# An LSTM followed by a routed FFN, with the FFN's input tiles turned by DMA from 16-bit parts instead of by TensorE from 32-bit rows

### What is the reference?

```python
# LSTM over the 128 steps, h0 = cond
a = x_t @ Wx + b + prev_h @ Wh                  # 4 gates of 128
i, f, o = sigmoid(a[:, :128]), sigmoid(a[:, 128:256]), sigmoid(a[:, 256:384])
g = tanh(a[:, 384:])
c = f * prev_c + i * g
h = o * tanh(c)                                 # hs: (32, 128, 128)

# FFN on the 4096 rows of hs
normed = hs * rsqrt(mean(hs ** 2) + 1e-8) * norm_weight
shared = relu(normed @ sw1 + sb1) @ sw2 + sb2
probs = sigmoid(normed @ router_w.T)            # 8 experts
scores, idx = top_k(probs, 2)
w = scores / (sum(scores) + 1e-6)
routed = sum of w * (relu(normed @ ew1[e] + eb1[e]) @ ew2[e] + eb2[e]) over the two experts
out = x + shared + routed
```

### Which lines change?

- `x_row` holds each row as two float16 parts, high and low. They are made once per group from `misc_ps`, the high part by ScalarE and the low one by VectorE, already scaled by `X_SCALE`.
- `x_sorted` holds the two parts (512 bytes a row, as before). For the shared FFN the rows of `x_row` are also saved to a new DRAM tensor `x_rows`.
- A quad is loaded by one DMA transpose, straight into the layout that `layer1` reads (`x_parts`, three slots). `turn`, `turn_ps`, `quad_hi` and `quad_lo` are gone, and the register load of the packed expert numbers stands at the head of the quad's first unit.
- The freed PSUM bank makes a third `z_ps`.
- The five zero fills of `x_sorted` move from the start to steps 24, 30, 36, 42 and 48; the scatters leave out the steps that precede a multiple of 4; the turn of the next `x` moves from step 2 to step 3 of each group, behind the counts; units start at other steps: `LOAD_STEPS` (3) behind the step in which their quad may be loaded.

```diff
...
 GIVEN = N + 1 + E
+LOAD_STEPS = 3
+ZERO_AT = [24, 30, 36, 42, 48]
...
     def __init__(self):
         self.compare, self.count, self.place = {}, {}, {}
         self.scatter = {}
-        quads = [Quad(max(GS * QU * (q + 1) + 2, W1_AT + 5), None, QU * q, QU) for q in range(G // QU)]
+        quads = [Quad(max(GS * QU * (q + 1) + 4, W1_AT + 4), None, QU * q, QU) for q in range(G // QU)]
         for c in range(NC):
             end = GS * (first_group(c) + CHUNKS[c])
             late = end >= T
             self.compare[c] = end + 2
-            self.count[c] = end + (5 if late else 7)
+            self.count[c] = end + (5 if late else 6)
+            at = self.count[c]
             for i in range(CHUNKS[c]):
-                self.scatter[first_group(c) + i] = self.count[c] + 1 + i
-            ready = self.count[c] + CHUNKS[c] + 3
+                at += 2 if (at + 1) % GS == 0 and at + 1 < T else 1
+                self.scatter[first_group(c) + i] = at
+            ready = at + 2
             quads += [Quad(ready, c, QU * q, min(QU, tiles(c) - QU * q)) for q in range(quads_in(c))]
         quads.sort(key=lambda q: (q.ready, q.chunk is not None, q.chunk or 0, q.first))
         self.quads = quads
-        free, last = 0, -2
-        self.unit_at, self.second_at, self.turn_at, self.out_at = {}, {}, {}, {}
+        free = 0
+        self.unit_at, self.second_at, self.out_at = {}, {}, {}
+        self.load, self.keep = {}, {}
         n = 0
         for i, q in enumerate(quads):
             q.i = i
-            q.turn = max(q.ready, free - 2, last + 2)
-            last = q.turn
-            self.turn_at[q.turn] = q
-            first = max(q.turn + 2, free)
+            first = max(q.ready, free)
             q.unit0 = n
             for j in range(q.units):
                 self.unit_at[first + j] = (q, j)
                 self.second_at[first + j + 1] = (q, j)
             n += q.units
-            free = first + q.units
+            q.first_at, free = first, first + q.units
             q.out = free + 1
             self.out_at[q.out] = q
+            begin = q.begin
+            if i >= XT_SLOTS:
+                begin = max(begin, quads[i - XT_SLOTS].first_at + quads[i - XT_SLOTS].units)
+            self.load.setdefault(begin, []).append(q)
         self.units = n
-        self.load = {}
         for i, q in enumerate([q for q in quads if not q.shared]):
             q.r = i
             q.word = sum(quads_in(c) for c in range(q.chunk)) + q.first // QU
-            before = [p for p in quads if not p.shared][i - XR_SLOTS] if i >= XR_SLOTS else None
...
 def turns_x(s):
     g = s // GS + 2
-    return g if s % GS == 2 and g < G else None
+    return g if s % GS == 3 and g < G else None
...
         for s in range(PLAN.end):
             if turns_rows(s) is not None:
                 self.order.append(("rows", turns_rows(s)))
-            if turns_x(s) is not None:
-                self.order.append(("x", turns_x(s)))
             for c in range(NC):
                 if PLAN.count[c] == s:
                     self.order.append(("counts", c))
+            if turns_x(s) is not None:
+                self.order.append(("x", turns_x(s)))
...
         h_a, h_b = sb("h_a", [128, T * N], F16), sb("h_b", [128, T * N], F16)
-        x_row = sb("x_row", [128, G, D])
...
 
-        x_in = [sb(f"x_in{i}", [128, QU, D]) for i in range(XR_SLOTS)]
-        x_hi = [sb(f"x_hi{i}", [128, QU * 128], F16) for i in range(2)]
-        x_lo = [sb(f"x_lo{i}", [128, QU * 128], F16) for i in range(2)]
+        x_parts = [sb(f"x_parts{i}", [128, 2, QU * 128], F16) for i in range(XT_SLOTS)]
...
-        turn_ps = ps("turn_ps")
         misc_ps = ps("misc_ps")
 
 
-        x_sorted = [nc.dram_tensor(f"x_sorted{i}", (tiles(i) * 128, D), F32, kind="Internal").ap() for i in range(NC)]
+        x_sorted = [nc.dram_tensor(f"x_sorted{i}", (tiles(i) * 128, 2 * D), F16, kind="Internal").ap() for i in range(NC)]
...
-            for c in range(NC):
-                sp.dma_start(x_sorted[c].rearrange("(u p) d -> p u d", p=128),
-                             zeros[:, :].unsqueeze(1).broadcast_to([128, tiles(c), D])).then_inc(s_zeroed[c], 16)
             load_x(5)
             load_x(6)
 
             for s in range(PLAN.end):
+                if s in ZERO_AT:
+                    c = ZERO_AT.index(s)
+                    sp.dma_start(x_sorted[c].rearrange("(u p) d -> p u d", p=128),
+                                 zeros[:, :].unsqueeze(1).broadcast_to([128, tiles(c), 2 * D])).then_inc(s_zeroed[c], 16)
                 if s in PLAN.out_at and not PLAN.out_at[s].shared:
                     q = PLAN.out_at[s]
                     sp.wait_ge(s_eo_read, q.i + 1)
                     g = PLAN.final[s]
                     sp.wait_ge(s_final, g + 1)
                     sp.dma_start(out[:, GS * g:GS * (g + 1), :].rearrange("n t d -> t n d"), x_all[:, g, :]).then_inc(s_out, 16)
+                if s in PLAN.keep:
+                    q = PLAN.keep[s]
+                    sp.wait_ge(s_misc_read, MISC.of("rows", q.first + q.units - 1) + 1)
+                    sp.dma_start(x_rows[q.first * 128:(q.first + q.units) * 128, :].rearrange("(u p) d -> p u d", p=128),
+                                 x_row[:, q.first:q.first + q.units, :, :].rearrange("p u k d -> p u (k d)")).then_inc(s_saved[q.s], 16)
                 for q in PLAN.load.get(s, []):
-                    sp.wait_ge(s_scatter[q.chunk], 32 * CHUNKS[q.chunk])
-                    if q.r >= XR_SLOTS:
-                        sp.wait_ge(s_turned, PLAN.routed[q.r - XR_SLOTS].i + 1)
+                    if q.shared:
+                        sp.wait_ge(s_saved[q.s], 16)
+                    else:
+                        sp.wait_ge(s_scatter[q.chunk], 32 * CHUNKS[q.chunk])
+                    if q.i >= XT_SLOTS:
+                        p = PLAN.quads[q.i - XT_SLOTS]
+                        sp.wait_ge(s_z, p.unit0 + p.units)
                     rows = slice(q.first * 128, (q.first + q.units) * 128)
-                    sp.dma_start(x_in[q.r % XR_SLOTS][:, 0:q.units, :],
-                                 x_sorted[q.chunk][rows, :].rearrange("(u p) d -> p u d", p=128)).then_inc(s_x_in[q.r % XR_SLOTS], 16)
+                    source = x_rows if q.shared else x_sorted[q.chunk]
+                    sp.dma_start_transpose(x_parts[q.i % XT_SLOTS][:, :, 0:q.units * 128], source[rows, :]).then_inc(s_parts[q.i % XT_SLOTS], 16)
             sp.wait_ge(s_out, 16 * G)
 
...
-            def quad_hi(q):
-                act.wait_ge(s_turned, q.i + 1)
-                nc.scalar.activation(x_hi[q.i % 2][:, 0:q.units * 128], turn_ps[:, 0:q.units * 128], ACT.Copy, scale=X_SCALE).then_inc(s_hi, 1)
+            nc.scalar.copy(x_t[1][:, :], z_ps[0][:, 0:128]).then_inc(s_xt01, 1)
 
...
                     act.wait_ge(s_c, s + 1)
                     nc.scalar.activation(tanh_c[:, :], gates[(s + 1) % 2][:, GATES, :], ACT.Tanh, scale=0.5).then_inc(s_tanh_c, 1)
-                if s - 1 in PLAN.turn_at:
-                    quad_hi(PLAN.turn_at[s - 1])
+                g = turns_rows(s - 1)
+                if g is not None:
+                    act.wait_ge(s_rms, g + 1)
+                    act.wait_ge(s_raw, g + 1)
+                    nc.scalar.mul(x_row[:, g, 0, :], misc_ps[:, 0:D], rms[:, g:g + 1]).then_inc(s_hi, 1)
                 if s in PLAN.unit_at:
                     relu(*PLAN.unit_at[s])
                 g = turns_rows(s - 1)
                 if g is not None:
-                    act.wait_ge(s_rms, g + 1)
-                    act.wait_ge(s_raw, g + 1)
-                    nc.scalar.mul(x_row[:, g, :], misc_ps[:, 0:D], rms[:, g:g + 1]).then_inc(s_misc_read, 1)
...
-            def quad_lo(q):
-                dve.wait_ge(s_hi, q.i + 1)
-                width = q.units * 128
-                nc.vector.scalar_tensor_tensor(x_lo[q.i % 2][:, 0:width], turn_ps[:, 0:width], X_SCALE, x_hi[q.i % 2][:, 0:width],
-                                               ALU.mult, ALU.subtract).then_inc(s_lo, 1)
...
                                             AX.X, ALU.add).then_inc(s_raw, 1)
                 prepare(s)
-                if s - 1 in PLAN.turn_at:
-                    quad_lo(PLAN.turn_at[s - 1])
+                g = turns_rows(s - 1)
+                if g is not None:
+                    dve.wait_ge(s_hi, g + 1)
+                    nc.vector.scalar_tensor_tensor(x_row[:, g, 1, :], misc_ps[:, 0:D], rms[:, g:g + 1], x_row[:, g, 0, :],
+                                                   ALU.mult, ALU.subtract).then_inc(s_misc_read, 1)
                 if s in PLAN.out_at:
...
 
             packed = {}
 
-            def turn(q):
-                source = x_row[:, q.first:q.first + q.units, :] if q.shared else x_in[q.r % XR_SLOTS]
-                wait(pe, s_lo, q.i)
-                if q.i == 0:
-                    pe.wait_ge(s_w1_unit, 1)
-                if q.shared:
```

(83 more changed lines are left out.)

### What does the profiler show before the change?

One profiled execution on the slowest core, in us unless ns is written; L12 is line 12 of the kernel. 1 busy time (PEld: TensorE's weight loads), 2 busy tenths in 40 slices (PEclk: granted clock), 3 DMA queues, 4 the chain that ended last, 5 costly groups with the idle time before them and its releaser, 6 DMA issues. The chain is left out here.

```text
span 489.4 us, 14518 instructions
## 1 busy us (share of the span) xinstructions
PE 418.2 (85%) x5001; PEld 367.2 (75%) x5001; DVE 251.5 (51%) x1138; ACT 222.5 (45%) x616; POOL 154.0 (31%) x246
## 2 busy tenths in 40 slices
PE   4666695695699999999999999999999799999950
PEld 3445594584489889999988999888879678888850
DVE  5676857775346654454786445644845143111331
ACT  2335765453355555555544555555543223333310
POOL 4001001107500064014721767300037772000751
PEclk9999986595579999999999999999999899999985
DMA  5579720001211113102311223220012333221241
GB/s 176 188 208 289 217 68 2 0 2 45 75 46 34 40 62 94 45 24 61 92 52 30 66 84 114 67 68 24 23 40 94 115 100 101 65 60 40 76 118 28
DMA packets 57948, 38.32 MB, mean 78 GB/s; under 512 B 3443, under 2 KB 54423, under 8 KB 57882
## 3 DMA queue, kind: packets, MB, share of 16 engines
q1 hardware_dynamic: 53498, 28.48, 20.0%
q0 software_dynamic: 4096, 8.40, 5.8%
q10 hardware_dynamic: 288, 0.52, 0.3%
HBM read 18.12 MB, written 19.27 MB: 76 GB/s over the span
## 5 line engine op out<-in xcount | busy, mean ns | idle before, releaser
L969 PE MATMUL eo_ps<-w,h 128*128 (+1 forms) x1048 | 149.4, 286 | 0.0
L969 PEld LDWEIGHTS eo_ps<-w,h 128*128 128x128 f32 x1048 | 128.2, 193 | 2.5 <-issue 0.3
L507 ACT ACTIVATE h<-z_ps,z_unit 128x512 f32<-128x512 f32 x131 | 89.5, 683 | 64.4 <-PE z_ps L954 61.3
L954 PE MATMUL z_ps<-x_hi,w 128*128 128x128 f16 x524 | 101.9, 223 | 0.0
L952 PE MATMUL z_ps<-x_hi,w 128*128 128x128 f16 x524 | 101.6, 223 | 0.1
L953 PE MATMUL z_ps<-x_lo,w 128*128 128x128 f16 x524 | 100.6, 221 | 0.0
L512 ACT ACTIVATE gates<-gate_ps,unit 128x128 f32<-128x128 f32 x128 | 47.0, 367 | 86.4 <-PE gate_ps L872 81.3
L478 POOL DMA_INDIRECT got<-eo_sorted,place x64 | 61.1, 955 | 72.9 <-DMA eo_sorted<-eo_sb 51.9
L797 DVE SCALAR_TENSOR_TENSOR uv<-gates 128x64 f32<-128x64 f32 x128 | 28.6, 224 | 100.8 <-ACT gates L512 99.9
L454 POOL TENSOR_TENSOR sum_eps<-sum_sq,eps_rms 128x1 f32<-128x1 f32 x32 | 6.9, 215 | 230.4 <-ACT square L518 230.2
L872 PEld LDWEIGHTS gate_ps<-h_a,wh_parts 128*128 128x128 f16 x1016 | 42.0, 100 | 45.2 <-DVE h_a L805 42.8
(11 more groups left out here) (157 smaller groups left out, 550.1 us busy)
## 6 DMA issues: line engine op xcount, KB each, us to landing
x_in<-x_sorted SPq DMA_DIRECT2D x21, 256.0 KB, 2.9
eo_sorted<-eo_sb SPq DMA_DIRECT2D x21, 256.0 KB
x_sorted<-zeros SPq DMA_DIRECT2D x3, 1472.0 KB, 11.9
x_all<-in_x_dram SPq DMA_DIRECT2D x32, 64.0 KB
w_raw<-in_L_ffn_ew_dram SPq DMA_DIRECT2D x2, 1024.0 KB, 7.8
w<-in_L_ffn_ew_dram SPq DMA_DIRECT2D x4, 512.0 KB, 7.3
out_dram<-x_all SPq DMA_DIRECT2D x32, 64.0 KB
x_sorted<-zeros SPq DMA_DIRECT2D x1, 1216.0 KB, 12.5
```

What stands on the lines that cost most here:

```text
L507: nc.scalar.activation(h[u % H_SLOTS][:, :], z_ps[u % 2][:, :], ACT.Relu, scale=z_unit[:, 0:1]).then_inc(s_relu, 1)
L954: last = nc.tensor.matmul(out_k, w1[:, 1, k, e, :], x_hi[q.i % 2][:, cols], start=False, stop=(k == KT - 1), skip_group_check=True)
L969: last = nc.tensor.matmul(eo, h[u % H_SLOTS][:, k * 128:(k + 1) * 128], w2[:, k, e, :], start=False, stop=(k == KT - 1), skip_group_check= ...
```

### What were the times without the change?

| what | value |
|---|---|
| time, median of 3 runs | 492.99 us (492.51 to 493.21) |
| the profiled execution's own time | 491.17 us |
| its span in the profile | 489.4 us |
| mean granted TensorE clock | 0.929 |
| TensorE (PE) matmul busy | 418.2 us, 85% |
| TensorE weight load (PEld) busy | 367.2 us, 75% |
| VectorE (DVE) busy | 251.5 us, 51% |
| ScalarE (ACT) busy | 222.5 us, 45% |
| GpSimd (POOL) busy | 154.0 us, 31% |
| TensorE turns into `turn_ps` from `x_in` / from `x_row` | 99 / 32 |
| first turn from `x_row`, first from `x_in`, last from `x_in` | 55.7, 144.1, 461.8 us |
| ScalarE `x_hi` from `turn_ps` | 34 times, median 0.579 us |
| VectorE `x_lo` from `turn_ps` | 34 times, median 0.691 us |
| load of one quad into `x_in` (256 KB), issue to landing | 2.9 us median |

### What was predicted before the run?

TensorE's queue was taken as the bound from about 144 to 462 us; 493.0 - 13.5 (turns) - 3 (waits) + 3.8 (two units) - 1.3 (given back) + 2 (late load) = 481 us, 8 in 10 between 474 and 500 us.

### What happened to the run time?

The kernel now needs 3.6% less time.

The changed kernel takes 475.2 us (median of 4 runs, 474.38 to 475.69) against 492.98 us: 17.8 us less, ratio 0.9639 (95% interval 0.9622 to 0.9656). The profiled execution took 475.01 us with a span of 473.3 us, at a mean granted clock of 0.931.

The account below looks back on a forecast made before the run.

Parts of the forecast that it names:

- The placement: 3 us of waits: TensorE's 2.7 us wait for the first `x_in` and 2.0 us of `misc_ps` waits may go; 3 us counted.
- The turns: 13.5 us: TensorE's queue, dense stretch: about 123 of 131 turns leave it at 0.11 us each, saving 13.5 us.
- The register load should stay hidden: Head of each quad: the register load there should stay hidden; no time was counted for it.
- The splits count nothing: ScalarE and VectorE: splits get cheaper, but these engines don't bound the dense stretch; nothing counted.
- Two units more behind the LSTM: 3.8 us, less 1.3 us: First dense unit moves from step 52 to 54: 3.8 us added at the end, 1.3 us back from steps 52 and 53.
- the forecast's rival: Behind the LSTM: slots run dry, loads pace 46 units at 10 us a quad, 28 us more, about 509 us; slower 0.26.
- Transposing loads come late: 2 us, and may be slow unseen: Ahead of the first routed unit: first of three loads may come late, 2 us; later ones may be five times slower unseen.

### Why the prediction held, and which of its terms were off

The kernel before turned its tiles on TensorE and split them on ScalarE and VectorE; the changed one loads them by DMA transposes and has GpSimd's and SyncE's work at other steps. The forecast was 481 us, 12 us less, in a range of 474 to 500 us; the kernel took 475.2 us, 17.8 us less. The direction and the range held. The composition did not: the term of the turns was too large, and the placement, counted with 3 us, was the largest. That the total still fell within 6 us of the forecast owes something to errors that cancel.

**The main cause.** Of the 17.8 us, 9.8 us come from the placement, that is the new steps of scatters, counts, the turn of x and the zero fills: the old kernel with the placement alone took 482.5 us (ratio 0.9801), and 482.9 us with the zero fills left at the start. The other 8.0 us come from the rest of the change: DMA transposes in place of turns and splits, a third `z_ps`, later units. The 8.0 us are net of what that rest costs: two units more behind the LSTM (an estimate of 3.8 us), the idle time ahead of units' first matmuls (6.8 us where it was 0.2), and 127.4 us instead of 124.8 to step 48. Without the placement the rest is no gain, at 495.0 us (ratio 1.0042). In the changed kernel the placement is thus worth 19.9 us, and 13.0 us of that is the move of the zero fills, which the old kernel did not need.

**"The placement: 3 us of waits."** This step failed; it measured 9.8 us. It was read from the waits of TensorE from 135 us on, for the first rows behind the LSTM (2.7 us) and for `misc_ps` (2.0 us), the PSUM bank that the group's rows, the counts and the turn of x share. The earlier stall was outside that window: at 131 us GpSimd made a norm's factor behind four scatters, with 3.2 us of ScalarE's waiting and 2.8 us of TensorE's. With the placement alone this stretch, step 48 to 56, took 2.9 us less. The first rows behind the LSTM cost not just 2.7 us but also a stretch of 3.4 us at the half clock after the wait; by the starts of units 94 to 96 these two take 3.9 us. From step 56 to 127 the placement alone saves a further 2.3 us; the waits for `misc_ps` from 135 us on fall from 3.0 us (2.0 us in the forecast's row and 1.0 us beside it) to 0.6 us, and the remainder is open.

**"The turns: 13.5 us."** The mechanism was right and the size off: put back into the changed kernel's queue, with two `z_ps` banks, they cost 7.5 us. The time that they occupy was read rightly, 0.44 us a quad (119 turns stand behind 144 us, not 123, which makes 0.4 us); what failed is that a busy queue makes every freed microsecond a saved one. From step 56 to 127 the turns put back cost 6.2 us. Over the last 32 units they cost 0.5 us, though they occupy 3.3 us. Units with an expert take 2.20 us there against 1.89 us for those of the shared FFN. Only the former have register instructions between their matmuls (four in each `layer2`, 0.04 us each), so TensorE's issue probably sets their pace; no run took the registers out. The 7.5 us may be too low for what taking the turns out gave: the turns put back fill part of the idle time that the moved register load leaves (next paragraph), and over the last 32 units the changed kernel is 3.3 us faster than the old one, not 0.5 us.

**"The register load should stay hidden."** It did not: with the load (0.30 us) at the head of the quad's first unit, TensorE idles 6.8 us in 20 places ahead of that unit's first matmul. The old kernel had it two steps earlier, behind the turns, and 0.2 us of such idle time in the dense stretch. The Trainium skill, "DMA: Bandwidth & Descriptors", section "Latency and other measured facts", gives such a load a floor of some 600 ns; the median of 0.30 us here is half of that, and the measurement decides. What moving the load back would give was not tried.

**"The splits count nothing."** This missed: with only their two passes per quad put back (0.57 us of ScalarE, 0.67 us of VectorE) and two `z_ps` banks instead of three, the kernel took 4.2 us more, some 0.5 us of it an artefact of the setup. A busy TensorE then waits for a relu that comes late (2.9 us in 6 places), which it doesn't in the changed kernel. How much of this is the passes' and how much the third bank's, which the forecast left out, was not tried.

**"Two units more behind the LSTM: 3.8 us, less 1.3 us."** Not settled. Turns and splits are worth 7.5 + 4.2 = 11.7 us by putting each back, but the rest of the change gained 8.0 us. The 3.7 us between are near the two units' 3.8 us, but the 11.7 us may count the third bank twice and hold 0.5 us of setup. The 1.3 us to be given back by the steps without units don't show: from step 48 to 56 the changed kernel takes 19.5 us, as the old one does with the placement alone. The later start was not run by itself. (Behind step 127 stand 47 units in the old kernel and 49 in the changed one, where the forecast's rival had 46.)

**"Transposing loads come late: 2 us, and may be slow unseen."** They cost nothing that shows: 3.4 us to land against 2.9 us, where two quads' time was to spare; one idle time of 1.2 us at the first routed unit is an issue's, not a load's (the wait for the load takes 0.05 us there, and the register load behind it 0.49 us). The Trainium skill, "DMA: Bandwidth & Descriptors", section "Rules for kernel authors", advises issuing a DMA early and waiting on it late, so that its fixed cost overlaps; the trace agrees, with no wait for a transposing load in the changed kernel. The rival, three slots running dry at 10 us a quad, did not come. What can hold a load up is what stands ahead of it in SyncE's queue. With the zero fills left at the start of the changed kernel, the shared FFN's first rows leave at 66.6 instead of 52.2 us, TensorE waits 11.8 us, and the kernel takes 488.1 us (ratio 0.9902). The forecast named no such cost, and the change avoided it by moving the fills.

### What carries over to other kernels?

Follow every engine's queue that feeds the bound one: a factor of 0.8 us of GpSimd's time, queued behind four scatters (2.9 us in its stretch), and a scatter queued behind the last rows (3.9 us) were worth nearly as much here as the 7.5 us of 131 matmuls put back on the busiest engine, and the placement as a whole was worth more. Where a new round trip through DRAM goes through a queue, look at what stands ahead of it there, and judge moves of placement together, since one alone (the turn of x, +9.3 us) can cost what the set gains. Price work taken from a busy engine stretch by stretch. And read a run that puts work back with care: it prices the work in the new kernel, where it can fill idle time that the change itself has made.

### What did the runs show of the hardware?

- A DMA transpose of 512 rows of two 128-element float16 parts (256 KB) landed in 3.4 us (3.0 to 6.7 us), against 2.9 us for the plain load of the same bytes, and took 1.23 us of SyncE's queue against 0.36 us.
- 30 float32 turns added to the last 32 units of the changed kernel occupied 3.3 us of TensorE's time and cost only 0.5 us.
- A wait of TensorE of 2.7 us in the dense stretch of the kernel before was followed by 3.4 us at a granted clock of 1.2 GHz; with the placement undone in the changed kernel, a wait of 5.6 us in that place (to 398.4 us) went with 6.8 us at that clock, from 396.2 us on. In the changed kernel, without such a wait, the clock stayed at 2.4 GHz from 150 to 455 us.
- In the old kernel with only the turn of x moved, waits of 3.6 and 3.0 us went with 6.8 us each at 1.2 GHz.
